# Context maximum, its exponential and the scan of W placed late in the slot; low halves of the normalised rows on GpSimd

**Profile.** The page is one execution under the profiler, slowest core; times in us unless marked ns, Lnnn a source line. Parts: engine busy times, 40 slices in busy tenths (PEclk is TensorE's granted clock), DMA queues, the critical chain, the costliest instruction groups (busy, mean ns, idle before and its releaser), DMA issues. The chain is left out here.

```text
span 3293.0 us, 40743 instructions
## 1 busy us (share of the span) xinstructions
PE 2759.8 (84%) x16704; PEld 1556.8 (47%) x16704; DVE 1650.8 (50%) x3422; ACT 1060.8 (32%) x1511; POOL 212.1 (6%) x652
## 2 busy tenths in 40 slices
PE   2578678586786876877877599999999999999999
PEld 2445455454554544544553244444444444444444
DVE  6776677766766777667774632222222222222221
ACT  5553545535545454454442511101111101111100
POOL 0010001010010010110100000000000000000000
PEclk6788889798898898988899799999999999999999
DMA  5534646346455373554553622232222222222221
GB/s 215 150 89 147 168 121 193 120 116 198 109 156 148 115 210 101 141 176 127 149 141 106 204 77 77 64 77 56 73 77 77 68 74 62 67 77 77 71 58 39
DMA packets 462206, 376.62 MB, mean 114 GB/s; under 512 B 408067, under 2 KB 408067, under 8 KB 436995
## 3 DMA queue, kind: packets, MB, share of 16 engines
q1 hardware_dynamic: 462022, 374.03, 39.8%
HBM read 206.20 MB, written 67.11 MB: 83 GB/s over the span
## 5 line engine op out<-in xcount | busy, mean ns | idle before, releaser
L185 PE MATMUL bw_bank<-wt,lnT 128*128 128x512 f16 x4608 | 1012.9, 380 | 3.1 <-DVE wt L172 3.1
L185 PEld LDWEIGHTS bw_bank<-wt,lnT 128*128 128x128 f16 x4608 | 450.9, 98 | 545.4 <-DVE wt L172 5.0
L1381 DVE SCALAR_TENSOR_TENSOR xt<-bw_bank,unscale,xt 128x512 f32<-128x512 f32 x128 | 93.1, 748 | 790.9 <-PE bw_bank L1493 790.9
L185 PE MATMUL w_bank<-ra_sb,ln2T 128*128 128x136 f16 x1536 | 162.5, 300 | 249.9 <-DVE xt L704 244.6
L185 PE MATMUL w_bank<-ctxN,probT 128*128 128x512 f16 x1536 | 339.8, 380 | 26.2 <-DVE ctxN L172 13.7
L185 PE MATMUL bw_bank<-w,lnT 128*128 128x512 f16 x1536 | 337.4, 379 | 0.0
L1335 ACT ACTIVATE gate<-gate,small 128x4 f32<-128x4 f32 x32 | 9.5, 297 | 944.5 <-DVE small L1406 944.5
L1063 PE MATMUL w_bank<-kv,work_b 128*128 128x130 f32 x1024 | 160.2, 307 | 144.2 <-DVE xt L1001 115.8
L185 PEld LDWEIGHTS w_bank<-ra_sb,ln2T 128*128 128x128 f16 x1536 | 155.7, 139 | 257.4 <-DVE xt L704 251.4
L185 PEld LDWEIGHTS w_bank<-ctxN,probT 128*128 128x128 f16 x1536 | 147.9, 98 | 217.9 <-DVE probT L694 26.9
L185 PEld LDWEIGHTS bw_bank<-w,lnT 128*128 128x128 f16 x1536 | 148.2, 98 | 174.2 <-issue 0.8
(11 more groups left out here) (170 smaller groups left out, 3138.9 us busy)
## 6 DMA issues: line engine op xcount, KB each, us to landing
xt<-x SPq DMA_DIRECT2D x64, 1024.0 KB, 6.9
crow<-c_rows SPq DMA_DIRECT2D x32, 1024.0 KB, 7.0
ctxN<-c_rows SPq DMA_DIRECT2D x32, 1024.0 KB, 7.1
x<-xt SPq DMA_DIRECT2D x32, 1024.0 KB, 4.5
out<-xt SPq DMA_DIRECT2D x32, 1024.0 KB, 4.8
w<-c_cols SPq DMA_DIRECT2D x16, 1024.0 KB, 9.0
work_b<-w SPq DMA_DIRECT2D x32, 512.0 KB, 7.7
ctxT<-c_cols SPq DMA_DIRECT2D x16, 1024.0 KB, 9.0
```

Source lines behind the costliest of these rows:

```text
L185: last = nc.tensor.matmul(dst, left(hl, c), right(hr, c), start=(c == 0 and n == 0), stop=(stop and c == blocks - 1 and n == 2))
L1381: nc.vector.scalar_tensor_tensor(part, wbank.bank("main", slot, k)[:], unscale[:, 0:1], part, ALU.mult, ALU.add).then_inc(wbank.sem("main" ...
```

**Timings so far.**

| what | value |
|---|---|
| device time, median of 3 | 3289.01 us (3288.31 to 3291.48) |
| the profiled execution: its time, its span | 3295.02 us, 3293.0 us |
| PE busy in the span | 2759.8 us (84%) |
| DVE busy, ACT busy, POOL busy | 1650.8 us, 1060.8 us, 212.1 us |
| 1000 to 1200 us (first stage): PE, DVE, ACT, POOL busy | 149.97, 139.34, 91.61, 18.60 of 200 us |
| 1700 to 3293 us (second stage): PE, DVE busy | 1524.02, 451.92 of 1593 us |

**Computes.**

```python
x = x + _L0_xattn_ref(_layernorm(x), ctx, ctx)   # softmax(q) @ (softmax_over_channels(k)^T v), 64-wide heads
x = x + _L0_ffn_ref(_layernorm(x), route_w, A, Bw)   # top-1 of 8 experts, rank-16 A and B
x = x + _L1_xattn_ref(_layernorm(x), ctx)   # softmax(x ctx^T) ctx
x = x + _L1_ffn_ref(_layernorm(x), W, b, A, B, gate_w, gate_b)   # x W^T + b, plus a gated rank-64 term
```

**Patch.** Within the first stage only:

- The maximum of the context rows (`ncmax`, DVE) moves from ahead of the `attn1` additions to after the statistics of `up`; the exponential (`crow`, ACT) that needs it moves from early in the slot to after the `ln3` normalisation.
- The first two of the four statistics instructions of the next tile (`ln1_stats((0, 1))`, DVE) move to the place ahead of the `attn1` additions.
- The scan of `W` (ACT) moves from early in the slot to between the copy of `probT` and the second half of the `ln2` normalisation.
- The four low halves of a slot (`ln_lows`, two for `ln2`, two for `ln3`) move from DVE to POOL. DVE gets a wait ahead of `num`: `work_a`, which `num` writes, must have been read by POOL.

```diff
@@ -314,7 +314,7 @@
     tbank = Banks(nc, ctx, "t", counted("t_filled", T_STAGES))
     wbank = Banks(nc, ctx, "w", counted("w_filled", W_STAGES))
 
-    steps = counted("steps", [("num", 6, 0), ("attn1", 4, 0), ("down", 5, -1), ("ln1a", 2, 1), ("scores", 1, -2),
+    steps = counted("steps", [("num", 6, 0), ("ln1a", 2, 1), ("attn1", 4, 0), ("down", 5, -1), ("scores", 1, -2),
                               ("ln1b", 2, 1), ("kvs", 2, 1), ("up", 4, -1), ("pv", 2, -2)])
     stats_ready = counted("stats_ready", [("attn1", 1, 0), ("ln1", 1, 1), ("up", 1, -1)])
     pool_steps = counted("pool_steps", [("attn1", 3, 0), ("ln1", 2, 1), ("up", 3, -1)])
@@ -526,11 +526,24 @@
                     nc.gpsimd.tensor_tensor(shift[:, one], shift1[:, one], rstd[:, one], ALU.mult
                                             ).then_inc(rstd_ready.sem, 1)
 
+            def ln_lows(slot, stage, offset, half, loaded, g):
+
+                t = slot.n + offset
+                part = slice(g * D // 2, (g + 1) * D // 2)
+                if t > 0:
+                    pool.wait_ge(loaded[g][1], 16 * t)
+                pool.wait_ge(ln_high.sem, ln_high.after(stage, slot, g + 1))
+                nc.gpsimd.tensor_tensor(half[:, 1, part], work_a[:].rearrange("p a b -> p (a b)")[:, part],
+                                        half[:, 0, part], ALU.subtract).then_inc(ln_low.sem, 1)
+
             def stages(slot):
                 if here(slot, 0):
                     layernorm_scale(slot, "attn1", LN2)
                 if here(slot, 1):
                     layernorm_scale(slot, "ln1", LN1)
+                if here(slot, 0):
+                    for g in range(2):
+                        ln_lows(slot, "ln2", 0, ln2_half, ln2_loaded, g)
                 if slot.n == -1:
 
                     pool.wait_ge(rmax_ready, 2)
@@ -545,6 +558,8 @@
                                                    ).then_inc(gbound_ready, 1)
                 if here(slot, -1):
                     layernorm_scale(slot, "up", LN3)
+                    for g in range(2):
+                        ln_lows(slot, "ln3", -1, ln3_half, ln3_loaded, g)
                 if slot.n == tiles:
 
                     pool.wait_ge(tmax_ready, 2)
@@ -624,17 +639,6 @@
                     split_rows(b - 1, 1 - p, range(N_EARLY))
                 if here(slot, 2) and j == 2 and slot.n > 0:
                     bound_cols(b, p, range(B_EARLY, DC))
-                if here(slot, 0):
-
-                    act.wait_ge(scan_loaded.sem, scan_loaded.after("scan", slot))
-                    nc.scalar.activation(work_b[:, 0:share], work_b[:, 0:share], ACT.Abs,
-                                         accum_out=wmax[:, slot.n:slot.n + 1]).then_inc(scanned.sem, 1)
-                if here(slot, 2):
-
-                    par = slot.n % 2
-                    act.wait_ge(cmax_ready.sem, cmax_ready.after("cexp", slot))
-                    nc.scalar.activation(crow[:], crow[:], ACT.Exp, bias=ncmax[:], accum_out=csum[:, par:par + 1]
-                                         ).then_inc(cexp_ready.sem, 1)
                 if slot.n == first:
                     bound_cols(0, 0, range(DC))
                 if here(slot, -1):
@@ -652,6 +656,11 @@
                     normalise(slot, "ln2", LN2, 0, ln2_half, ln2_loaded, 0)
                 if here(slot, -2):
                     high("probT", slot, probT, 1, scale=PS)
+                if here(slot, 0):
+
+                    act.wait_ge(scan_loaded.sem, scan_loaded.after("scan", slot))
+                    nc.scalar.activation(work_b[:, 0:share], work_b[:, 0:share], ACT.Abs,
+                                         accum_out=wmax[:, slot.n:slot.n + 1]).then_inc(scanned.sem, 1)
                 if here(slot, 0):
                     normalise(slot, "ln2", LN2, 0, ln2_half, ln2_loaded, 1)
                 if j == 2 and here(slot, -2):
@@ -676,6 +685,12 @@
                     act.wait_ge(rstd_ready.sem, rstd_ready.after("up", slot))
                     for g in range(2):
                         normalise(slot, "ln3", LN3, -1, ln3_half, ln3_loaded, g)
+                if here(slot, 2):
+
+                    par = slot.n % 2
+                    act.wait_ge(cmax_ready.sem, cmax_ready.after("cexp", slot))
+                    nc.scalar.activation(crow[:], crow[:], ACT.Exp, bias=ncmax[:], accum_out=csum[:, par:par + 1]
+                                         ).then_inc(cexp_ready.sem, 1)
                 if j == 2 and here(slot, 2):
                     split_cols(b, p, range(T_EARLY))
                 if slot.n == tiles:
@@ -717,16 +732,6 @@
                 dve.wait_ge(steps.sem, base + NQ)
                 nc.vector.memset(fence[:], 0.0)
                 nc.vector.bn_aggr(mv[:, which, :], st6[:, which, :, :]).then_inc(stats_ready.sem, 1)
-
-            def ln_lows(slot, stage, offset, half, loaded, g):
-
-                t = slot.n + offset
-                part = slice(g * D // 2, (g + 1) * D // 2)
-                if t > 0:
-                    dve.wait_ge(loaded[g][1], 16 * t)
-                dve.wait_ge(ln_high.sem, ln_high.after(stage, slot, g + 1))
-                nc.vector.tensor_tensor(half[:, 1, part], work_a[:].rearrange("p a b -> p (a b)")[:, part],
-                                        half[:, 0, part], ALU.subtract).then_inc(ln_low.sem, 1)
 
             def route_scale():
 
@@ -860,6 +865,11 @@
                         low("expT", slot, expT, k, PS)
 
 
+                if here(slot, 0) and here(slot, -2):
+
+                    dve.wait_ge(ln_low.sem, ln_low.after("ln3", slot.back(1)))
+                elif here(slot, 0) and here(slot, -1):
+                    dve.wait_ge(ln_low.sem, ln_low.after("ln2", slot.back(1)))
                 reciprocals(0)
                 for k in range(RING):
                     if k + 1 < RING:
@@ -877,9 +887,14 @@
                     split_cols(b, p, range(T_EARLY, DC))
                 if j == 2 and here(slot, -2):
                     split_rows(b - 1, 1 - p, range(N_EARLY))
-                if here(slot, 2):
-                    dve.wait_ge(c_loaded.sem, c_loaded.after("load", slot))
-                    nc.vector.tensor_reduce(ncmax[:], crow[:], AX_X, ALU.max, negate=True).then_inc(cmax_ready.sem, 1)
+                def ln1_stats(parts):
+                    if here(slot, 1):
+                        b1, j1 = batch(slot, 1)
+                        dve.wait_ge(x_loaded[j1], b1 * 16 + 16)
+                        for k in parts:
+                            nc.vector.bn_stats(st6[:, LN1, k, :], xt[:, j1, k * Q:(k + 1) * Q]).then_inc(steps.sem, 1)
+
+                ln1_stats((0, 1))
                 if here(slot, 0):
                     add(slot, "attn1", 0)
                     stats(slot, "attn1", 0, LN2)
@@ -906,14 +921,6 @@
                                             route[:, 3, :].unsqueeze(2).broadcast_to([P, E, R]), ALU.mult
                                             ).then_inc(wh_ready.sem, 1)
 
-                def ln1_stats(parts):
-                    if here(slot, 1):
-                        b1, j1 = batch(slot, 1)
-                        dve.wait_ge(x_loaded[j1], b1 * 16 + 16)
-                        for k in parts:
-                            nc.vector.bn_stats(st6[:, LN1, k, :], xt[:, j1, k * Q:(k + 1) * Q]).then_inc(steps.sem, 1)
-
-                ln1_stats((0, 1))
                 if here(slot, -2):
                     par = (slot.n - 2) // TPB % 2
                     tbank.wait_filled(dve, "scores", slot)
@@ -932,10 +939,6 @@
                     dve.wait_ge(steps.sem, steps.after("ln1b", slot))
                     nc.vector.memset(fence[:], 0.0)
                     nc.vector.bn_aggr(mv[:, LN1, :], st6[:, LN1, :, :]).then_inc(stats_ready.sem, 1)
-                if slot.n == first:
-                    bound(0)
-                    ctx_scale(0, 0)
-                    split_cols(0, 0, range(T_EARLY))
                 if here(slot, 1):
 
                     par = (slot.n + 1) % 2
@@ -958,6 +961,13 @@
                 if here(slot, -1):
                     add(slot, "up", -1, row_scale[:])
                     stats(slot, "up", -1, LN3)
+                if here(slot, 2):
+                    dve.wait_ge(c_loaded.sem, c_loaded.after("load", slot))
+                    nc.vector.tensor_reduce(ncmax[:], crow[:], AX_X, ALU.max, negate=True).then_inc(cmax_ready.sem, 1)
+                if slot.n == first:
+                    bound(0)
+                    ctx_scale(0, 0)
+                    split_cols(0, 0, range(T_EARLY))
                 if slot.n == -1:
                     dve.wait_ge(ra_loaded, 16)
                     nc.vector.tensor_reduce(rmax[:, 0:1], ra_raw, AX_X, ALU.max, apply_absolute_value=True
@@ -976,9 +986,6 @@
                         nc.vector.tensor_reduce(tmax[rows, col:col + 1], up_raw[rows], AX_X, ALU.max,
                                                 apply_absolute_value=True).then_inc(up_scanned, 1)
                     route_lows()
```

(15 more changed lines are left out.)

**Outcome.** Change in run time: -2.8%.

The changed kernel takes 3198.44 us (median of 4, 3190.64 to 3202.78) against 3288.66 us for the kernel before in the same comparison: a ratio of 0.9724, 95% interval 0.9702 to 0.9746. That is 90 us less, where the prediction summed up 165.

A forecast was written before the change was run, and what follows sets the result against it. PE sets the first stage's pace, held up by DVE through the ring of banks. Per batch 14 us at the attn1 addition plus 8 at slot ends gave at most 176 us, about 165: 3125 us, between 3075 and 3200.

The forecast's parts named there:

- what was foreseen for a plain slot: First stage, plain slot: nearly all of PE's 5.65 us idle ahead of the next product goes, and 2 us at its end.
- the sum: First stage: 14 us a batch at the attn1 addition plus 8 at slot ends; at most 176 us, about 165 expected.
- The step that failed: Plain slot, attn1 addition: with the maximum late it follows the transposes at once; nearly all of PE's 5.65 us idle goes.
- 1.5 us for the addition: Two slots of each batch, where DVE splits the new context: perhaps 1.5 us of PE's wait for the attn1 addition goes.
- 2 us for the end of the slot: End of every slot: pv additions come earlier without ln3 low halves between them; 2 us a slot, 8 a batch.
- GpSimd's price: POOL in each slot: four low halves make 10 us and fit; small operations average 438 ns, so some are held up.
- The estimate of about 2.4 us for a low half: POOL's time for 1024 columns, estimated from 294 ns for 128; twice DVE's.
- the mean of 438 ns of GpSimd's small operations: POOL's small operations on a single column before the change; read as some of them being held up.

**Why the prediction was right in its direction and nearly twice too large.**

**The main cause of the measured outcome.** The change took one wait for a load off PE's path and put a shorter one in its place. Before, DVE stood 7.14 us in a plain slot (one of the two slots of a batch in which no context is split) at the maximum of the context rows, whose load was still running, and worked 2.29 us on it, ahead of the `attn1` addition that frees PE's banks. Taking the maximum and its exponential to the end of the slot is worth 226 us where the low halves are on GpSimd and the statistics at their old place: the kernel took 3273.94 us with the maximum early and 3048.15 us with it late. But the change also put half of the next tile's statistics ahead of the same addition, and these wait for the load of `x`: 5.3 to 8.1 us in a plain slot, 130.8 us over the stage. With the statistics alone put back to their old place the changed kernel took 3061.66 instead of 3198.44 us. So without them the gain is some 230 us; 137 us of it were given back, and 90 us were left.

The prediction was 3125 us, between 3075 and 3200: the measured time lies inside by 1.6 us. That is luck in part, as the next paragraphs show: the waits gave less than half of what was foreseen for a plain slot, and PE's faster clock and a shorter run-up, neither of them in the sum, made up for some of it.

**The step that failed.** The prediction said that with the maximum late the addition follows the transposes at once, and that nearly all of the 5.65 us of PE's idle time per plain slot goes. It looked at what was taken away from ahead of the addition, not at what was put there. The wait ahead of the product behind the addition fell only from a mean of 5.24 to 3.42 us in the 14 plain slots; between 2.6 and 5.5 us of it stayed in each. The rows needed were at hand. In a plain slot of before, the load of `x` was issued next to that of the context rows, for which DVE then waited until 697.94 us, and the statistics ran only at 708.08, without a wait:

```profile
690.72 0.33 SPq L397 DMA_DIRECT2D xt<-x  x1
691.09 0.43 SPq L418 DMA_DIRECT2D crow<-c_rows  x1
...
708.08 1.28 DVE L914 BATCH_NORM_STATS2 st<-xt 128x6 f32<-128x512 f32 x2
```

**Context slots.** The other two slots of a batch handle a new context. The prediction counted 1.5 us for the addition and 2 us for the end of the slot in all of them. Those behind the two plain slots gave 2.6 us, held by the same load; without the early statistics they give 10.1 (61.02 to 50.93 us). The slots in which GpSimd reduces the bound of the next context gave nothing, 61.08 to 61.41 us. There the low halves on GpSimd delay the reduction, and the scale of `ln3` (small operations on GpSimd), the exponential and the transposes of the context rows follow it. With the two `ln2` low halves made on VectorE in just these seven slots they took 55.98 us, and the kernel 3159.25 us. PE's new wait there carries the name of the exponential on ScalarE, but GpSimd's queue had a large part in it: with that change alone the wait, 10.2 to 10.8 us a slot, became 2.0 to 3.1. The last context slot of the stage, in which there is no maximum to take away, lost 8 us to the early statistics: 57.38 us, against 49.05 before and 49.06 with the statistics put back.

**The end of a plain slot.** The prediction expected 2 us from low halves that no longer stand between the `pv` additions. PE's wait on those additions fell from 63.6 to 0.5 us between 400 and 1200 us, so this part came out as said. With the low halves back on VectorE the changed kernel took 3249.8 us, so their move is worth 51 us there. Alone, without the late maximum, it brought 18 us (3273.94 us): PE then waits longer for the addition behind the maximum (a mean of 6.87 instead of 5.24 us in plain slots), and a plain slot's gaps stay at 7.4 us in all.

**GpSimd's price.** The estimate of about 2.4 us for a low half was close: 2.13 us. The Trainium skill, in "GPSIMD Engine Reference", section 3.1, puts GpSimd at 1.96 times VectorE's time for an addition of two inputs of 2048 float32 numbers. Here, on 1024 numbers, the ratio was 2134 to 1207 ns, 1.77. The Trainium skill, in section 4.1 of the same page, advises VectorE for elementwise work. The runs here agree that VectorE is faster at it, and show that the slower engine still paid off where it was idle (51 us), and cost where a reduction stood behind it on that engine (39 us back when two low halves of those slots left it).

The prediction read the mean of 438 ns of GpSimd's small operations as some being held up, and set that down as part of the price. Some were, but by the work that the change takes off VectorE. In a plain slot of before:

```profile
674.50 2.29 DVE L728 TENSOR_TENSOR ln_half<-work_a,ln_half 128x1024 f16<-128x1024 f32 x2
674.66 1.04 POOL L513 TENSOR_TENSOR shift<-mv,consts 128x1 f32<-128x1 f32 x1 [6.76 <-DVE mv L719]
675.66 1.18 POOL L514 TENSOR_TENSOR veps<-mv,consts 128x1 f32<-128x1 f32 x1
```

In the trace of before, every one of these two operations that took over 0.3 us ran beside a low half on VectorE, and none of the others, at 0.19 us, did. The mean of the second fell from 438 to 194 ns with the change, and stood at 209 ns with the low halves back on VectorE but behind the late maximum, where the two hardly meet any more.

**What the sum left out.** Beside PE's waits the prediction set nothing for PE's clock. In a plain slot of before, PE was busy 39.95 us at a granted clock of 0.93; with almost no wait left (the statistics put back), the same matmuls took 36.78 us at 1.00. That is 3.2 us a plain slot that no wait shows. Of the 7.65 us (5.65 and 2) foreseen for a plain slot the change brought 5.39 on the mean, 3.47 of them in PE's gaps (7.42 to 3.95 us) and 1.92 in shorter busy time (40.26 to 38.34 us); over 14 slots the latter makes 27 us. With the statistics put back it brought 10.37, more than the waits alone could give. The run-up to the first `pv` product became 16 us shorter, which was not foreseen either; nor were the 8 us lost in the last context slot.

**What to carry to other kernels.**

When an instruction is moved off a path, look at what moves into its place, and at what that waits for: here 1.29 us of statistics a slot cost 137 us, as their operand was still being loaded. Work for an idle engine is priced by its slack on that engine, slot by slot: here a reduction that holds GpSimd for 14 us, once in four slots, left those slots without a gain. And count what a wait costs beyond itself: here PE's matmuls took 36.78 us in a plain slot almost without waits and 40.26 us in one with 7.42 us of them.

**What was not expected of the hardware.**

PE's granted clock in the product behind a wait. The rows are stretches of one product of 48 matmuls; the columns are the window, its length, busy us of PE, PEld, DVE, ACT and POOL with counts, granted clock, DMA share and GB/s. Of the kernel before, behind 5.65 us of idle time:

```profile
700.80:706.20 5.40, 5.32 (x48) 5.32 (x49) 4.46 (x10) 1.56 (x2) 0.74 (x3) 0.50 0.01 3
```

Of the changed kernel, behind 2.78 and 2.64 us:

```profile
653.40:656.30 2.90, 2.84 (x48) 2.85 (x49) 2.90 (x5) 0.00 (x0) 0.00 (x0) 1.00 0.44 178
693.50:697.90 4.40, 4.31 (x49) 4.32 (x50) 4.36 (x10) 0.00 (x0) 0.00 (x0) 0.64 0.30 122
```

Behind 5.65 us the clock was at its lower level, 1.2 GHz, through the whole product, which took 5.62 us. Behind almost equal waits of 2.78 and 2.64 us it was once at 2.4 GHz throughout (3.01 us) and once lower for a part (4.46 us): so the length of the wait alone does not tell the price.

GpSimd's reduction over partitions shows 0.41 us of work, with 5.85 us ahead of it and 7.32 us behind it in which nothing the profile shows was waited for.
